# Cross-attention with LoRA: order of loads, folded weights and the first context chunk

**Profile.** One profiled execution on the slowest core, in us unless ns is written; L12 is line 12 of the kernel. 1 busy time (PEld: TensorE's weight loads), 2 busy tenths in 40 slices (PEclk: granted clock), 3 DMA queues, 4 the chain that ended last, 5 costly groups with the idle time before them and its releaser, 6 DMA issues.

```text
span 338.9 us, 6048 instructions; the slowest of 8 cores (330.5 to 338.9 us)
## 1 busy us (share of the span) xinstructions
PE 317.9 (94%) x2404; PEld 229.5 (68%) x2404; DVE 217.4 (64%) x287; ACT 190.8 (56%) x368; POOL 127.5 (38%) x92
## 2 busy tenths in 40 slices
PE   4789899999969999999999999989999999989996
PEld 4789788999969986556555556546546556556664
DVE  2389890416748996758778777838778774640063
ACT  4384762427520147747857657737757767856620
POOL 2000611011500115367356455716446645724510
PEclk9799999999998999999999999979999999999999
DMA  6997889996290000790973864942794906924833
GB/s 168 269 344 203 233 223 222 240 268 173 47 230 5 0 2 0 150 209 21 190 172 60 169 140 84 186 102 53 146 274 89 181 2 114 226 96 92 158 125 125
DMA packets 22636, 49.08 MB, mean 145 GB/s; under 512 B 2768, under 2 KB 12496, under 8 KB 22608
## 3 DMA queue, kind: packets, MB, share of 16 engines
q1 hardware_dynamic: 18000, 31.92, 35.4%
q0 software_dynamic: 4608, 16.78, 27.0%
HBM read 23.82 MB, written 3.15 MB: 80 GB/s over the span
## 4 chain that ended last, share of the span: by engine, by line
PE 52%; DMA 28%; POOL 7%; ACT 4%; SPq 3%; DVE 3%; issue 2%; POOLq 0%
DMA run_sum<-probs 21%; PE first L929 10%; PE bank L942 9%; PE first L991 5%; PE bank L956 5%; PE bank L970 5%; PE bank L851 5%; PE bank L841 4%; POOL run_sum L452 4%; DMA wq_raw<-in_wq 3%; PE first L851 3%; PE bank L853 2%; DMA k_stack<-keys 2%; POOL chunk L426 2%; ACT probs L584 2%
## 5 line engine op out<-in xcount | busy, mean ns | idle before, releaser
L703 DVE TENSOR_REDUCE part_max<-first 128x1 f32<-128x804 f32 x128 | 123.3, 986 | 42.3 <-PE first L929 41.0
L584 ACT ACTIVATE probs<-bank 128x512 f32<-128x512 f32 (+1 forms) x208 | 110.4, 599 | 64.0 <-PE bank L942 63.2
L942 PE MATMUL bank<-q_stack,k_stack 128*128 128x512 f32 (+1 forms) x208 | 80.0, 423 | 0.3 <-ACT probs L584 0.3
L452 POOL TENSOR_TENSOR run_sum<-probs 128x1024 f32<-128x1024 f32 x24 | 59.8, 2493 | 43.9 <-ACT probs L584 43.9
L929 PE MATMUL first<-k_stack,q_stack 96*128 96x402 f32 x256 | 72.0, 363 | 3.2 <-DMA k_stack<-keys 2.6
L929 PEld LDWEIGHTS first<-k_stack,q_stack 96*128 96x128 f32 x256 | 45.5, 192 | 20.8 <-DVE part_max L703 7.8
L956 PE MATMUL bank<-probs,values 128*32 128x256 f32 (+1 forms) x832 | 57.3, 386 | 0.0
L942 PEld LDWEIGHTS bank<-q_stack,k_stack 128*128 128x128 f32 (+1 forms) x208 | 35.5, 187 | 23.0 <-issue 12.8
L450 POOL DMA_DIRECT2D run_sum<-probs x32 | 27.8, 877 | 47.7 <-DMA run_sum<-probs 28.8
L956 PEld LDWEIGHTS bank<-probs,values 128*32 128x32 f32 (+1 forms) x832 | 21.0, 109 | 26.0 <-ACT probs L584 11.3
L811 PE MATMUL first<-x_parts,chunk 128*128 128x256 f32 x192 | 27.6, 304 | 7.7 <-ACT chunk L472 4.8
(11 more groups left out here) (83 smaller groups left out, 330.0 us busy)
## 6 DMA issues: line engine op xcount, KB each, us to landing
run_sum<-probs POOLq DMA_DIRECT2D x32, 512.0 KB, 5.7
k_stack<-keys SPq DMA_DIRECT2D x24, 201.0 KB, 5.3
wq_raw<-in_wq SPq DMA_DIRECT2D x7, 512.0 KB, 8.8
ctx_raw<-in_ctxT SPq DMA_DIRECT2D x16, 192.0 KB, 8.0
q_stack<-q_scr SPq DMA_DIRECT2D x24, 128.0 KB, 5.6
wo_raw<-in_wo SPq DMA_DIRECT2D x5, 512.0 KB, 5.7
wq_raw<-in_wkv SPq DMA_DIRECT2D x8, 256.0 KB, 5.0
ctx_raw<-in_ctxT SPq DMA_DIRECT2D x16, 128.0 KB, 5.2
```

Source lines behind the costliest of these rows:

```text
L452: nc.gpsimd.tensor_tensor(run_sum[:, j, :], probs[:, run[0], :] if i == 1 else run_sum[:, j, :], probs[:, tile, :], ALU.add).then_inc(adde ...
L584: nc.scalar.activation(probs[0:rows, t, h * BANK:(h + 1) * BANK], second[j % NSB][0:rows, :], ACT.Exp, scale=SCALE).then_inc(exp_done, 1)
L703: nc.vector.tensor_reduce(part_max[:, u, half:half + 1], first[:, 2 * half:2 * half + 2, 0:CH], AX.XY, ALU.max).then_inc(first_read, 1)
L942: nc.tensor.matmul(second[j % NSB][0:rows_of(kt), :], k_stack[n % NS][:, kt * P:kt * P + rows_of(kt)], q_stack[n % NS][:, h * BANK:(h + 1) ...
```

**Timings so far.**

- time, median of 2 runs: 338.61 us (337.95 to 339.26)
- the profiled execution's time: 340.69 us
- its span, slowest core: 338.9 us
- spans of the eight cores: 330.5 to 338.9 us
- TensorE busy, of the span: 317.9 us, 94%
- VectorE: 217.4 us, 64%
- ScalarE: 190.8 us, 56%
- GpSimd: 127.5 us, 38%
- stretch 34.65 to 43.93: TensorE busy: 7.33 of 9.28 us
- stretch 43.93 to 58.73: TensorE busy: 14.80 of 14.80 us

**Reference program.**

```python
def lora(x, W, A, B):
    return x @ W + 2.0 * (x @ A @ B)              # A: 1024 x 16, B: 16 x N
q = lora(hidden, Wq, Aq, Bq)                      # (4, 512, 1024), 32 heads of 32
k = lora(traces, Wk, Ak, Bk)                      # (4, 1601, 256),  8 heads of 32
v = lora(traces, Wv, Av, Bv)
k, v = repeat(k, 4), repeat(v, 4)                 # four query heads share one
attn = softmax(q @ k.T / sqrt(32))
out = hidden + lora(attn @ v, Wo, Ao, Bo)         # all float32
```

**Patch.** The loads of the LoRA matrices move from behind query weight 2 to behind weight 6, those of the fold matrices from behind 3 to behind 7, and their splits with them. The loads of the folded weights and of the first context chunk alternate. Seven of eight fold products stood in the query phase; now three do, one stands behind it, and four stand within the first chunk. The first chunk is projected with the contraction outside: at each step both key halves, and the values of all three tiles two steps behind. GpSimd makes the low parts of all eight tiles of the first chunk (five before). The copies of the LoRA product and of the queries move between the splits of the folded weights.

```diff
--- before.py
+++ after.py
@@ -122,10 +122,12 @@
 FIRST_KEYS = K_UNIT[NC - 1, 0] + 1
 
 
-FOLDS_BEFORE = {(6, 0): (0, 1), (6, 4): (2,), (7, None): (3,), (7, 0): (4,), (7, 4): (5,), (KT, 0): (6,)}
-CTX_ON_POOL = 5
-CTX_BEHIND = {3: (0,), 4: (1,), 5: (2, 3), 6: (4, 5), 7: (6, 7)}
-XA_AFTER = 3
+LORA_AT, FOLD_AT = 6, KT - 1
+FOLDS_BEFORE = {(7, 2): (0,), (7, 6): (1,), (KT, 0): (2,)}
+FOLDS_AHEAD = 4
+CTX_ON_POOL = KT
+XA_AFTER, QUERIES_AFTER = 1, 3
+VALUES_BEHIND = 2
 V_ORDER = [*range(NT - 2), NT - 1, NT - 2]
 V_FIRST = STARTS[LATE]
 LATE_STEPS = [(None, k) for k in range(KT)] + [(i, k) for i in range(V_FIRST, NT - 1) for k in range(KT)]
@@ -334,17 +336,17 @@
                         sp.dma_start(wq_raw[:, 0, wq_piece(i)], wq[0:P, wq_piece(i)]).then_inc(wq_piece_loaded[i], 16)
                 else:
                     sp.dma_start(wq_raw[:, k % WQ_RAW, :], wq[k * P:(k + 1) * P, :]).then_inc(wq_loaded[k % WQ_RAW], 16)
-                if k == 2:
+                if k == LORA_AT:
                     load_lora(aq, bq)
-                if k == 3:
+                if k == FOLD_AT:
                     sp.dma_start(fold_a_raw[:, :], fold_a_in).then_inc(fold_loaded, 16)
                     sp.dma_start(fold_b_raw[:, :], fold_b_in).then_inc(fold_loaded, 16)
             for k in range(KT):
                 sp.wait_ge(wq_lo, wq_split(KT - WQ_RAW + k // 2))
                 sp.dma_start(wkv_raw[:, k, :], wkv_in[k * P:(k + 1) * P, :]).then_inc(wkv_loaded[k], 16)
-            for c in (0, 1):
-                for k in range(KT):
-                    load_ctx(c, k)
+                load_ctx(0, k)
+            for k in range(KT):
+                load_ctx(1, k)
             for i in range(KT // 2):
                 sp.wait_ge(q_lo, i + 1)
                 sp.dma_start(q_scr[2 * i * P:2 * (i + 1) * P, :, :].rearrange("(m p) c q -> p m c q", p=P),
@@ -541,17 +543,17 @@
 
             for k in range(KT):
                 split_wq(k)
-                if k == 3:
+                if k == LORA_AT:
                     split_lora(0)
-                if k == 5:
+                if k == FOLD_AT:
                     split_fold()
             for k in range(KT):
                 split_wkv(k)
+                split_ctx(0, k)
                 if k == XA_AFTER:
                     copy_xa(0, xa_bank)
-                for j in CTX_BEHIND.get(k, ()):
-                    split_ctx(0, j)
-            copy_queries()
+                if k == QUERIES_AFTER:
+                    copy_queries()
             for c in range(LATE):
                 for k in range(KT):
                     split_ctx(c + 1, k)
@@ -749,20 +751,19 @@
 
             for k in range(KT):
                 split_wq(k)
-                if k == 3:
+                if k == LORA_AT:
                     split_lora(0)
-                if k == 5:
+                if k == FOLD_AT:
                     split_fold()
             fold(0)
             for k in range(KT):
                 if k + 1 < KT:
                     fold(k + 1)
+                split_wkv(k)
                 if k == XA_AFTER:
                     low_xa(0, xa_bank)
-                split_wkv(k)
-            for k in range(CTX_ON_POOL, KT):
-                split_ctx(0, k)
-            low_queries()
+                if k == QUERIES_AFTER:
+                    low_queries()
             for c in range(LATE):
                 for k in range(KT):
                     split_ctx(c + 1, k)
@@ -880,7 +881,7 @@
                                         lora_xa[:, :], start=False, stop=True, skip_group_check=True)
                 if m % 2:
                     last.then_inc(q_ready, 1)
-            fold_product(KT - 1)
+            fold_product(FOLDS_AHEAD - 1)
 
 
             copied = {0: (q_lo, 1), 1: (q_lo, 2), 2: (q_lo, 3), 3: (q_lo, 4), 4: (xa_lo, 1),
@@ -906,7 +907,16 @@
                 v_product(i, k)
 
 
-            for c in range(LATE):
+            for k in range(KT + VALUES_BEHIND):
+                if k < KT:
+                    for m in range(MK):
+                        keys_of(0, m, k)
+                if k + FOLDS_AHEAD < KT:
+                    fold_product(k + FOLDS_AHEAD)
+                if k >= VALUES_BEHIND:
+                    for i in range(ENDS[0]):
+                        values_of(i, k - VALUES_BEHIND)
+            for c in range(1, LATE):
                 for m in range(MK):
                     for k in range(KT):
                         keys_of(c, m, k)
```

**Predicted.** The prediction took TensorE as the bound where the change acts. From 338.6 us it took 0.3 us for the earlier first-chunk end and added 1.5 us of late-chunk waits: about 339.8 us, range 335.5 to 344.

**After the run.** Change in run time: +1.6%.

The changed kernel takes 343.56 us, the median of 11 runs, against 338.28 us for the kernel before: 1.0163 times as long, with a 95% interval of 1.0124 to 1.0202. It is slower, by 5.3 us. The ratios here are of means and leave out executions in which a die ran at a visibly lower clock or that lay clearly above the rest (for the kernel before one of ten, at 366.25 us; for the changed kernel with the stores moved six of ten, so that its figure rests on four). Its profiled execution took 344.95 us; the slowest core's span is 343.2 us, and the cores lie between 338.8 and 343.2 us (before 330.5 to 338.9). The slowest core is core 1 here and was core 5 before, so single stamps of the two slowest cores differ by how each happened to run. Each mark in this table is therefore the median of the eight cores, read in every core's timeline. The marks of a kernel come from its one profiled execution.

A forecast was written before the change was run, and what follows sets the result against it.

The forecast's parts named there:

- a full slide of the transfers: Late chunks: the transfers behind the query stores slide by the full amount, up to 6 us, giving 344 us.
- The waits removed ahead of the first chunk: TensorE before 43.93 us: the 0.83 us query-weight wait and three 0.65 us waits (1.9 us) vanish, gain 2.7 us.
- The wait for the low part of the LoRA product: Last query products: TensorE waits an estimated 2.4 us, as VectorE does two folds and two weight splits first.
- The end of the first chunk: First chunk ends about where it did, 0.3 us earlier, with GpSimd and VectorE keeping up.
- The stores and the transfers: Query stores leave at about 52 us instead of 45.77; transfers behind them slide by up to 6 us.
- The price of the slide: Late chunks: about 1.5 us of new waits, with TensorE wanting the fourth chunk's split near 81.5 us.

**Why the prediction was right, and which of its terms was not.**

The forecast was 339.8 us with a range of 335.5 to 344, and 88% for within 2%. Measured were 343.56 us, 1.6% slower. Range and direction held, the point was 3.8 us too low, and the 344 us named for a full slide of the transfers is what came.

**The main cause of the loss is where the stores of the queries stand in the order of the transfers.** SyncE issues them behind all loads of the second chunk, each of which needs the matching slot of the first chunk to be split. The new order spreads those splits over the whole first chunk (on the slowest cores the last one ended at 53.5 us instead of 45.1), so the stores left at 52.9 us instead of 45.9, and all that follows left late with them. With the stores moved ahead of half of those loads, the changed kernel took 1.0009 of the time before (0.9962 to 1.0056) instead of 1.0163. With the stores alone delayed in the kernel before, to 53.7 us, it took 1.0205.

The steps of the forecast, one by one; times of marks are medians of the eight cores in one profiled execution of each kernel:

- *The waits removed ahead of the first chunk.* I put 0.83 us and 1.9 us on them, and in the profile of after both are gone. They were read on the slowest core alone; the other seven cores of the kernel before had a further wait of 0.65 to 2.2 us near 20 us, which I had not seen and which is gone too.
- *The wait for the low part of the LoRA product.* On this small product the last query products wait. I put 2.4 us on it; it is 3.05 us on every core. The two weight splits that VectorE makes ahead of it took 1.23 and 1.03 us instead of 0.7, as each overlapped a split on GpSimd. Two more costs were not in the forecast: the low part of the fold matrix was late (TensorE waited 0.68 us for it at 33.3 us, on the slowest core), and behind the 3.05 us wait the granted clock fell on all eight cores (0.57 to 0.79 over 38 to 46 us; on five cores of the kernel before it was 1.00).
- *The end of the first chunk.* I put it 0.3 us earlier. The median core starts the second chunk at 59.0 us, against 59.2 before. The end came out; the balance that gave it, gains of 2.7 us given back by one wait, did not hold part by part: the unforeseen costs and the unforeseen gain above about cancelled, which is in part luck.
- *The stores and the transfers.* I put them at about 52 us, with a slide of up to 6 us. They left at 52.9 us, and the fourth chunk's split began at 80.3 instead of 74.1, 6.2 us later. This was right.
- *The price of the slide.* This is the term that was mis-sized: I put 1.5 us of new waits on the late chunks, since TensorE wants the fourth chunk only at 81.5 us. By the first scores the kernel is 4.7 us late. I had compared one landing with one need and stopped there. The fourth chunk's split also frees the slot for the fifth chunk's load, and behind that load stand its own splits, the last keys and the load of the stacked keys (the copy of the keys in the layout that the first attention scores read). That load was issued at 95.4 us instead of 90.8, and TensorE's wait for it grew from 1.2 us to 4.1 (medians of the eight cores). Slack at one consumer was no slack for the chain through the buffer.

The rival theory was that the new wait for the LoRA product made the loss. Taking that wait away alone, by making the copies of the product ahead of the folds, left 1.0124; taking it away together with the move of the stores gave 0.9947, against 1.0009 with the stores alone. It is a cost of its own, about 0.6% by the last two ratios (whose intervals overlap a little) and 2.1 us by the mean of the cores' spans, 331.6 against 333.6. In the changed kernel its removal was worth 0.4% or 1.4 us of mean span, though it also let the stores leave 2.8 us earlier.

In the changed kernel SyncE issued its first load behind the stores at 57.15 us, directly behind the last store (slowest core), and the fourth chunk's split came 6.2 us late on the median core. The Trainium skill, "DMA: Bandwidth & Descriptors", section on queues, rings and completion order, says that each DMA engine takes the descriptors of one ring in order. By that the loads would also follow the 2 MB of stores within the engines; no run here separates this from the late issue, which alone holds the loads back.

What stays open is the part of the time that the first scores do not show. They are 4.7 us later and the time is 5.3 us longer in the changed kernel; with the stores alone delayed 3.5 us at the first scores went with 6.9 us in the time, and with the LoRA copies alone moved 1.2 us with 4.2. A second cost behind the first scores is likely, and the granted clock is the candidate. In these three kernels it fell behind the long wait for the stacked keys on eight, eight and seven of eight cores; in the kernel before, and in the two with the stores moved, on one of eight. Over the profiled executions of all seven kernels, the 28 cores whose clock stayed full there took 235.4 us from the first scores to their end, and the 28 whose clock fell 238.3 us. But with that wait filled with idle products the clock stayed full on six of eight cores, the stretch behind it was 1.9 us shorter, and the measured time did not follow (1.0147, 1.0098 to 1.0197). So that the clock is this second cost is not shown.

**What to carry to other kernels.**

When a change makes one stage smoother, follow the transfers that are issued in program order behind that stage: whatever is held up there is held up for everything behind it, and where the DMA engines are full later on, as here at 0.99 from 60 to 80 us in both kernels, there is little room to win it back. Place stores that nothing early waits for, but that a long queue stands behind, by when their data is ready, not behind loads that wait for buffers. And slack has to be measured along the buffer's whole chain, from landing over split and reuse to the last consumer, not at the first engine that needs the data.

**What the runs showed of the hardware.**

TensorE's granted clock: in the kernel before, seven cores waited 0.54 to 1.39 us for the stacked keys and the clock of the next microseconds stayed at 1.00, while the one that waited 2.58 us fell to 0.72 as the mean of 98 to 104 us, that is, for part of it at the lower of its two levels, 1.2 of 2.4 GHz. In the changed kernel all eight waited 2.9 to 5.0 us and all eight fell. It fell on all eight behind the 3.05 us wait for the LoRA product too, to 0.57 to 0.79 over 38 to 46 us, and was 1.00 there on all eight cores once the copies were moved and the wait was gone. The length of the wait alone does not settle it: with the stores moved, the clock fell on a core that had waited 1.89 us for the stacked keys (0.72 over 96 to 102 us) and stayed full on one that had waited 1.92, and with the LoRA copies moved it stayed full on one core that had waited 3.06 us.

What the lower clock costs can be read from the stretch between the first scores and the second set of scores, which follows the first key head's maxima: 24.6 to 24.7 us on the seven cores of the kernel before whose clock stayed full, 26.2 us on its eighth, 26.1 to 27.5 us on the cores of the changed kernel. The Trainium skill, "TensorE: Matmul & The Clock Gate", section on HAM oscillation, describes waits on DMA after which products start at the lower clock; by that, longer waits cost more than their own length, and the trace agrees for the stretch right behind: with the wait filled with idle products it took 24.6 us instead of 26.5, between the medians of the cores. The measured time did not show this gain.

GpSimd against VectorE: in the changed kernel, slowest core, a weight split of VectorE (L686) took 1.23 us where GpSimd (L428) was inside its split from 35.85 on, and 1.03 us where it was inside that from 37.41, against 0.68 us in the same kernel at 41.94, with no GpSimd split running:

```profile
36.18 1.23 DVE L686 TENSOR_TENSOR wkv<-wq_raw,wkv 128x512 fp32r<-128x512 f32 x1
...
41.94 0.68 DVE L686 TENSOR_TENSOR wkv<-wq_raw,wkv 128x512 fp32r<-128x512 f32 x1
```

The Trainium skill, "SBUF — State Buffer", section on who interferes with whom, says that a VectorE instruction with two inputs in SBUF contends with a GpSimd instruction that reads SBUF. The rows agree: the split that began at 36.18 ended at 37.41, 0.56 us after the end of GpSimd's at 36.85, which is nearly the 0.68 us that it takes alone.
